# A decoder layer on eight cores: third group's sums moved in TensorE's order, the first scores' lead and the ends reordered

## The edit

The sums of the third group (S_ACC from acc) are issued at the end of their step, behind its last scores and output product, and no longer in its middle. In the cross attention the fourth transposition stands behind three value products instead of six. In the lead of the self attention the last query unit's rotation moves from VectorE to GpSimd (with a buffer of its own), the first value products are taken without the low weight parts, and the value products end one place sooner. SyncE issues the rows of the first maxima ahead of the second half's first queries and of the next key weights. After the cross attention the output products go in another order, one low part moves from VectorE to GpSimd, and the last normalisation of two layers has two small operations fewer.

```diff
+def small_count(layer, t):
+
+    return 4 * (QT * layer + t) - 2 * max(layer - 1, 0)
...
         def rotor(i):
 
-            return (O_ACC, S_ACC)[i % 2]
+            return prob[:, 2, 0] if i == UNITS - 1 else (O_ACC, S_ACC)[i % 2][:, :]
...
-            stack_first_keys(SELF, 0, range(2))
-            stack_queries(SELF, 0, range(2))
+            for a in range(2):
+                stack_first_keys(SELF, 0, (a,))
+                stack_queries(SELF, 0, (a,))
             stack_first_keys(SELF, 0, (2,))
             stack_queries(SELF, 0, (2,))
             sp.wait_ge(cos_done, UNITS // 2)
...
             stack_first_keys(SELF, 0, range(FIRST, NC))
             stack_queries(SELF, 0, range(FIRST, NC))
             stack_first_keys(SELF, 1, range(1))
+            max_rows(SELF, 0)
             stack_queries(SELF, 1, range(1))
             load_next_keys(0)
-            max_rows(SELF, 0)
             load_next_keys(1)
             stack_first_keys(SELF, 1, range(1, NC))
...
                     for c in range(pool_heads(g)):
+                        if g == 1 and c == pool_heads(g) - 1:
+                            scale_out(layer, 0)
                         pool.wait_ge(g_evac, GI["score", layer, KT * g + 2, c] + 1)
                         pool.wait_ge(acc_added, acc_count(q, 1, c))
                         pool.tensor_tensor(acc[:, c], acc[:, c], p_tile(layer, KT * g + 2)[:, c],
                                            ALU.add).then_inc(acc_added, 1)
-                        if g == ALL_ADDED or g == 1:
+                        if g == ALL_ADDED:
                             pool.wait_ge(acc_added, acc_count(q, 2, c))
-                    if g == 1:
-                        scale_out(layer, 0)
                     between(g)
...
+                    base, short = small_count(layer, t), layer > SELF and t == QT - 1
+                    if not short:
+                        pool.tensor_tensor(ln[:, t, 1:2], mv[:, t, 0:1], minus_one[:, :], ALU.mult).then_inc(ln_small, 1)
+                    pool.wait_ge(ln_small, base + 1)
                     pool.tensor_tensor(ln[:, t, 2:3], ln[:, t, 0:1], neg_half[:, :], ALU.pow).then_inc(ln_small, 1)
-                    pool.wait_ge(ln_small, 4 * n + 3)
+                    if short:
+                        continue
+                    pool.wait_ge(ln_small, base + 3)
                     pool.tensor_tensor(ln[:, t, 3:4], ln[:, t, 1:2], ln[:, t, 2:3], ALU.mult).then_inc(ln_small, 1)
...
-            split_low("v0", 1, 3)
+            split_low("v0", 1, 2)
             times_cos(7)
-            split_low("v0", 3, KT)
+            split_low("v0", 2, KT)
+            turned, last = rotor(UNITS - 1), UNITS - 1
+            pool.wait_ge(swapped, UNITS)
+            pool.tensor_tensor(turned, turned, tables[KT - 1][:, 1], ALU.mult).then_inc(last_sin, 1)
+            pool.wait_ge(last_sin, 1)
+            pool.wait_ge(cos_done, UNITS)
+            pool.tensor_tensor(turned, turned, work_of(SELF, last)[1], ALU.add).then_inc(last_turned, 1)
+            pool.wait_ge(part_hi_done, UNITS)
+            pool.tensor_tensor(parts_of(SELF, last)[1], turned, parts_of(SELF, last)[0], ALU.subtract).then_inc(last_split, 1)
             for k in range(KT):
                 pool.wait_ge(o0_hi, k + 1)
                 pool.tensor_tensor(w_lo[SLOT["o0"]][:, k], acc[:, k], w_hi[SLOT["o0"]][:, k],
                                    ALU.subtract).then_inc(o0_lo, 1)
 
             pool.wait_ge(o0_lo, KT)
+            pool.wait_ge(bo_hi, 1)
+            pool.tensor_tensor(o_raw[0:1, :].bitcast(F32R), o_raw[0:1, :], inv_sum[0:1, :],
+                               ALU.subtract).then_inc(bo_lo, 1)
...
+            pool.wait_ge(half_hi, 2)
+            pool.tensor_tensor(o_lo[:, NGRP - 1, HALVES[1]], inv_sum[:, HALVES[1]], o_hi[:, NGRP - 1, HALVES[1]],
+                               ALU.subtract).then_inc(half_split, 1)
...
+            split_tile("v0", 1)
+            unit(SELF, 7)
+            for k in range(2, KT):
                 split_tile("v0", k)
-            unit(SELF, 7)
             round_unit(6)
-            round_unit(7)
             value(SELF, 0)
             value(SELF, 1)
+            round_unit(7)
+            value(SELF, 2)
             act.wait_ge(o_raw_in, 16)
             for k in range(KT):
                 act.activation(w_hi[SLOT["o0"]][:, k], acc[:, k], ACT.Identity).then_inc(o0_hi, 1)
             act.wait_ge(bo_in, 16)
             act.wait_ge(ones_rows, 32)
             act.activation(inv_sum[0:1, :].bitcast(F32R), o_raw[0:1, :], ACT.Identity).then_inc(bo_hi, 1)
-            value(SELF, 2)
             value(SELF, 3)
...
-                if n < KT:
-                    split_tile("k1", n)
+                if n in (2, 3, 6, 7):
+                    split_tile("k1", n - 2 - 2 * (n > 3))
...
-            for i in range(UNITS):
+            for i in range(UNITS - 1):
                 swap(i)
                 if i >= 1:
                     low_unit(i - 1)
                 times_sin(i)
                 rotated(i)
+            swap(UNITS - 1)
             reduce(SELF, 0, 0)
-            low_unit(UNITS - 1)
+            low_unit(UNITS - 2)
             reduce(SELF, 0, 1)
-            def low_bias(s):
-
-                if s == NC:
-                    dve.wait_ge(bo_hi, 1)
-                    dve.tensor_tensor(o_raw[0:1, :].bitcast(F32R), o_raw[0:1, :], inv_sum[0:1, :],
-                                      ALU.subtract).then_inc(bo_lo, 1)
-
-            lead(SELF, low_bias, 1)
+            lead(SELF, 1)
...
             inverse_half(1)
-            low_half(1)
...
+            def value_order(layer, m):
+
+                if layer == CROSS or m >= 6 * KT:
+                    t, n = divmod(m, 3 * KT)
+                    k, part = divmod(n, 3)
+                    return t, n, k, part
+                if m < 4 * KT:
+                    t, n = divmod(m, 2 * KT)
+                    k, part = divmod(n, 2)
+                    return t, n, k, 2 * part
+                t, k = divmod(m - 4 * KT, KT)
+                return t, 2 * KT + k, k, 1
...
-                            if n > 4 and kt == 1:
+                            if n > 4 and kt == 1 and g < NGRP - 1:
                                 sum_rest(layer, g - 1).then_inc(s_full, 1)
...
+                    if g == NGRP - 1 and kt == 1:
+                        sum_rest(layer, g - 1).then_inc(s_full, 1)
                     if n == turn_step(NGRP - 1):
                         turn_max(layer, NGRP - 1)
-                for t in range(1 if layer else QT):
+                for t in range(2 if layer else QT):
                     out_products(layer, t, (NGRP - 2,))
 
             def lead(layer, first, fill):
...
-                done = [min(12 * KT, 8 * m if m < 3 else 16 + -(-32 * (m - 2) // (2 * LEAD - 2))) for m in (n, n + 1)]
+                done = [min(12 * KT, 8 * m if m < 3 else 16 + -(-32 * (m - 2) // (2 * LEAD - 3))) for m in (n, n + 1)]
...
-            value_products(CROSS, 0, 6)
+            value_products(CROSS, 0, 3)
             turn(CROSS, QT - 1)
-            value_products(CROSS, 6, 3 * KT)
+            value_products(CROSS, 3, 3 * KT)
...
-            out_products(CROSS, 0, (NGRP - 1,))
-            for t in range(1, QT):
-                out_products(CROSS, t, (NGRP - 2, NGRP - 1))
+            for g, tiles in ((NGRP - 1, (0, 1)), (NGRP - 2, (2, 3)), (NGRP - 1, (2, 3))):
+                for t in tiles:
+                    out_products(CROSS, t, (g,))
...
```

More of the change, by code:

```diff
@@ L220, in decoder @@
         part_hi_done, unit_split, unit_split_pool = sem("part_hi_done"), sem("unit_split"), sem("unit_split_pool")
+        last_sin, last_turned, last_split = sem("last_sin"), sem("last_turned"), sem("last_split")
         k_in, k_rest_in = [sem(f"k_in{a}") for a in range(NC)], [sem(f"k_rest_in{a}") for a in range(NC)]
@@ L315, in stack_keys @@
             def stack_keys(layer, blocks):
-                sp.wait_ge(unit_split, UNITS + KT if layer else UNITS - 1)
+                sp.wait_ge(unit_split, UNITS - 1 + KT if layer else UNITS - 1)
                 hi, lo = parts(layer, "k")
@@ L325, in stack_first_keys @@
             def stack_first_keys(layer, half, blocks=range(FIRST)):
-                sp.wait_ge(unit_split, UNITS + 2 * half + 2 if layer else KT * half + 3)
+                sp.wait_ge(unit_split, UNITS - 1 + 2 * half + 2 if layer else KT * half + 3)
                 hi, lo = parts(layer, "k")
@@ L339, in stack_queries @@
                 elif layer == CROSS:
-                    sp.wait_ge(unit_split, UNITS + CROSS_DVE)
+                    sp.wait_ge(unit_split, UNITS - 1 + CROSS_DVE)
+                elif half:
+                    sp.wait_ge(last_split, 1)
                 else:
-                    sp.wait_ge(unit_split, KT * half + KT)
+                    sp.wait_ge(unit_split, KT)
                 hi, lo = parts(layer, "q")
@@ L353, in stack_first_queries @@
                 for j in range(2):
```

(68 more changed lines are left out.)

## What the kernel has to compute

```
x = layernorm(x + self_attention(x))            # q, k, v = x @ W + b; rotary on q and k; 16 heads of 32
x = layernorm(x + cross_attention(x, context))  # q from x, k and v from the context; no biases
x = layernorm(x + ffn(x))
# attention: softmax(q k^T / sqrt(32)) v, heads joined, then the output product with W0 or Wo
# ffn: s = x @ Win + bin; h = relu(s[..., None] * W1 + b1); g = sum_h(h * W2) + b2; out = g @ Wout + bout
# x, context: 8 x 512 x 512 float32; weights 512 x 512; Win 512 x 64; W1 64 x 16
```

## Where the time went without the edit

| what | before |
|---|---|
| device time, median of 3 (lowest to highest) | 260.16 us (259.02 to 270.05) |
| profiled execution: its time, span of its slowest core (core 2) | 260.03 us, 258.2 us |
| spans of the eight cores | 253.1 to 258.2 us |
| mean granted TensorE clock, cores 0 to 7 | 0.999 0.984 0.985 0.999 0.980 0.991 0.991 0.991 |
| busy, share of span: PE, DVE, ACT, POOL | 93%, 71%, 56%, 56% |
| chain that ended last: PE, DVE, POOL, issue, DMA | 66%, 12%, 7%, 5%, 3% |

### Its profile

How to read it: one execution, slowest core, us unless ns; L and a number is a source line. 1 busy time by engine, 2 the same in 40 slices (tenths; PEclk the granted TensorE clock), 3 DMA queues, 4 the chain that set the end, 5 groups by cost and what they waited for, 6 DMA issues and landing times.

```text
span 258.2 us, 3619 instructions; the slowest of 8 cores (253.1 to 258.2 us)
## 1 busy us (share of the span) xinstructions
PE 241.3 (93%) x1200; PEld 149.4 (58%) x1200; DVE 184.3 (71%) x266; ACT 144.9 (56%) x268; POOL 145.2 (56%) x159
## 2 busy tenths in 40 slices
PE   7989979994999999999999999999999998999991
PEld 7868758642444444444887788754444443558850
DVE  2479899962568889865696148878588799367853
ACT  3556644283556668653587235198577675725623
POOL 2099872536809988460078018109999884507254
PEclk9999999998699999999999999999999999999999
DMA  6997899693410040019518459783000000000004
GB/s 143 297 334 250 190 208 272 173 218 91 94 32 1 4 162 3 3 16 354 203 81 195 110 118 206 189 189 97 3 2 3 1 5 0 0 3 3 0 0 162
DMA packets 12266, 28.50 MB, mean 110 GB/s; under 512 B 4437, under 2 KB 4695, under 8 KB 11480
## 3 DMA queue, kind: packets, MB, share of 16 engines
q1 hardware_dynamic: 12248, 28.28, 40.9%
HBM read 14.44 MB, written 1.05 MB: 60 GB/s over the span
## 4 chain that ended last, share of the span: by engine, by line
PE 66%; DVE 12%; POOL 7%; issue 5%; DMA 3%; ACT 3%; SPq 2%; DVEq 0%; ACTq 0%; POOLq 0%
PE g L1432 12%; PE x L1310 10%; PE o_acc L1336 10%; PE g L1270 8%; PE g L1290 6%; PE x L1391 6%; PE s_acc L1352 6%; DMA k_stack<-prob 3%; PE x L1276 3%; DVE acc L1011 2%; SPq L332 2%; POOL w_lo L600 2%; PE x L1549 2%; POOL inv_sum L512 1%; PE x L1536 1%
## 5 line engine op out<-in xcount | busy, mean ns | idle before, releaser
L954 DVE TENSOR_REDUCE neg_max<-x 128x2 f32<-128x1024 f32 x64 | 75.7, 1215 | 18.6 <-PE x L1310 18.5
L736 ACT ACTIVATE prob<-g 128x512 f32<-128x512 f32 x112 | 60.9, 596 | 36.1 <-PE g L1432 31.8
L1432 PE MATMUL g<-q_stack,k_stack 98*128 98x512 f32 x128 | 48.7, 450 | 5.3 <-ACT prob L736 4.0
L1432 PEld LDWEIGHTS g<-q_stack,k_stack 98*128 98x128 f32 x128 | 22.4, 193 | 41.6 <-ACT prob L736 25.2
L1310 PE MATMUL x<-k_stack,q_stack 96*128 96x512 f32 x128 | 39.2, 409 | 0.1
L528 POOL TENSOR_TENSOR acc<-res,prob 128x512 f32<-128x512 f32 x16 | 21.6, 1368 | 18.9 <-PE s_acc L1352 11.8
L528 POOL TENSOR_TENSOR acc<-prob 128x512 f32<-128x512 f32 x16 | 21.6, 1373 | 17.2 <-ACT prob L736 11.6
L1336 PE MATMUL o_acc<-prob,values 128*32 128x512 f32 x224 | 30.7, 620 | 0.2
L1310 PEld LDWEIGHTS x<-k_stack,q_stack 96*128 96x128 f32 x128 | 23.9, 193 | 7.1 <-DVE neg_max L954 1.3
L540 POOL TENSOR_TENSOR acc<-acc,prob 128x512 f32<-128x512 f32 x18 | 24.2, 1359 | 3.0 <-ACT prob L736 2.2
L559 POOL TENSOR_TENSOR ln<-bn_mv,eps 128x1 f32<-128x1 f32 x12 | 3.1, 259 | 31.4 <-DVE bn_mv L1045 31.4
(11 more groups left out here) (186 smaller groups left out, 447.5 us busy)
## 6 DMA issues: line engine op xcount, KB each, us to landing
k_stack<-prob SPq DMA_DIRECT2D x42, 128.0 KB, 2.4
q_stack<-o_hi SPq DMA_DIRECT2D x16, 128.0 KB, 2.7
q_stack<-acc SPq DMA_DIRECT2D x14, 128.0 KB, 2.3
prob<-xT SPq DMA_DIRECT2D x4, 256.0 KB, 5.9
prob<-a_wq SPq DMA_DIRECT2D x4, 256.0 KB, 9.3
acc<-rotary SPq DMA_DIRECT2D x2, 512.0 KB, 8.5
res<-rotary SPq DMA_DIRECT2D x2, 512.0 KB, 11.6
raw<-a_wv SPq DMA_DIRECT2D x1, 1024.0 KB, 10.4
```

What stands on the lines that cost most here:

```text
L736: act.activation(p_tile(layer, n)[:, c], G[i % NG][:, :], ACT.Exp, scale=SCALE).then_inc(g_evac, 1)
L954: dve.reduce_max(neg_max[:, a % 2, col:col + 2], X[n % NX][:, :].rearrange("p (t k) -> p t k", t=2), AX.X, negate=True).then_inc(x_done, 1)
L1432: pe.matmul(g_bank(("score", layer, n, c))[:, :], k_stack[0:98, slot, P * kt:P * kt + P], q_stack[0:98, slot, :], start=True, stop=True).t ...
```

## Timing with the edit

The edit cost 1.2% of the run time.

| what | before | after |
|---|---|---|
| device time, median | 259.84 us (5 runs) | 262.27 us (5 runs) |
| ratio after to before, 95% interval | | 1.0123 (1.0077 to 1.017) |
| profiled execution: its time, span of its slowest core | 260.03 us, 258.2 us (core 2) | 261.79 us, 260.0 us (core 0) |
| median of the eight cores' spans | 255.2 us | 259.05 us |
| mean granted TensorE clock, cores 0 to 7 | 0.980 to 0.999 | 0.975 to 0.981 |

The kernel became slower by 1.2%, clear of its noise. Every ratio in this document is over the fast executions alone, without those in which one die ran at a visibly lower clock or which took over 1.5% more than the fastest, so it is not the quotient of the two medians. The median core lost 3.85 us, the slowest 1.8 us: before, the cores differed by 5.1 us, and now they differ by 2.4 us and all stand about where the slowest stood.

The account below looks back on a forecast made before the run. TensorE was taken to bound the kernel, busy 241.3 of 258.2 us. Terms -1.0 (late sums), -0.7 (end) and -0.3 (part of the lead) sum to -2.0 us, from 260.2 to 258.2 us; range 253.5 to 261.5 us.

Parts of the forecast that it names:

- The landing of the last key copy is unchanged within 1.5 us: Self attention's third step: the last key copy, which ScalarE's overwriting of old key parts awaits, lands unchanged within 1.5 us.
- emptier queue: Key copies of the self attention: an emptier queue and maxima about 1 us earlier give back some of 2.4 us.
- price for the issues: SyncE, ahead of the key copies: three query copies and a weight load now behind the maxima, four issues or 2.4 us.
- The lead's gain would turn into a longer wait: Self attention's lead: 1.3 us saved on low weight parts turns into a longer third-step stall; only 0.3 us counted as gain.
- The clock "stays": Behind the third step's stall: granted clock of 0.91 over the next 34 us, 3.1 us of lost clock, stays.
- -1.0 us for the late sums: Third group's sums: two waits for VectorE's last addition, 1.0 us, vanish; later sums have two steps of slack.
- -0.7 us at the end: Kernel's end: last low part's wait 0.3 us, VectorE's work to GpSimd 0.4, shorter last normalisation 0.2; together -0.7 by estimate.
- The way it could end on the other side: 262.5 us, if four later issues delay the last key copy by 2.4 us and cores with clock 0.999 drop too.

## Afterwards

### Why the prediction was wrong

It said 258.2 us, 2 us faster, and the kernel took 262.27 us, outside its range. **The main cause of the slowdown is the new order of SyncE's copies.** With the old order alone put back, the changed kernel took 259.4 us, ratio 0.9978 instead of 1.0123; with the new order and the four roundings of ScalarE that go with it put into the old kernel it took 264.91 us, ratio 1.017. A second, smaller cause is the self attention's late sums: they are shown to cost 1.55 us in their stretch, but not in the time, as the kernel took 262.68 us with them alone put back. With both undone it took 257.47 us, ratio 0.9937.

- **"The landing of the last key copy is unchanged within 1.5 us" is the step that failed.** The prediction saw that three query copies and a load now stood behind the maxima, and let earlier maxima and an emptier queue pay for them. The last key copy landed at 62.84 us in the mean of eight cores, and at 60.6 us before (seven cores, as it ended no wait on the eighth): +2.2 us, although the maxima were 1.9 us earlier. On the very core whose rows the prediction used (core 2) it was +0.9 us, inside its 1.5 us, so what it took from one core did not hold for the others. Its price for the issues, 2.4 us, came out: with maxima 1.9 us earlier the key copies were issued from 0.5 us later (core 1). What it had wrong was the relief.
- **The emptier queue gave nothing back; it was lost transfer.** On core 1 SyncE waits 4 us for the maxima in both kernels, and the DMA engines, which had work throughout 46 to 48 us before (share 1.05), stood at 0.28 there after. The shares from 44 to 58 us, in the mean of the cores, go with the landing: 1.03 with the old order in the changed kernel, where the wait for the keys was gone on seven of eight cores; 0.95 and a landing at 60.6 us before; 0.86 and 62.8 us after; 0.70 and 64.8 us with the new order alone in the old kernel. This is not shown core by core: on core 3 the share stayed at 1.04 after the change, and the copy still landed 2.5 us later, at 61.99 us. Why is not known.
- A wait ahead of a copy holds up every copy listed behind it: on core 1 SyncE issued nothing for 3.9 us in the changed kernel while it waited for the maxima. The Trainium skill ("DMA: Bandwidth & Descriptors", "Anatomy of one DMA — SWDGE (gpsimd) path") says that DMA engines do not wait on semaphores, and that the issuing sequencer does the waiting before it hands the transfer on. The trace agrees, by these 3.9 us.
- **The lead's gain would turn into a longer wait: right in kind, too small in size.** It counted 1.3 us for it. The maxima came 1.9 us earlier and TensorE reached its wait in the third step about 3 us earlier, and the wait grew from 2.5 to 8.0 us on one core (core 1) and from 3.7 us on the slowest core before to 7.4 us on the slowest after, as the later landing came on top.
- **The clock "stays": right for the slowest core, wrong for others.** TensorE's transpositions of the maxima, four in each attention, are the marks here. Before, four of eight cores ran from the second to the third in 14.7 us, with a granted clock of 1.00 from 63 to 97 us, and four took 16.0 to 16.6 us. After, every core took 15.4 to 17.1 us. So on the slowest core before, the lower clock cost about 1.9 us in that stretch (16.6 against 14.7 us), less than the 3.1 us put down for it. On core 1 after the change TensorE stood idle from 56.5 us, and its granted clock was 1.00 from 56 to 58, 0.88 from 58 to 60 and 0.50 from 60 to 66 us. The level of 0.50 is 1.2 GHz of 2.4 GHz. The Trainium skill ("TensorE: Matmul & The Clock Gate", "What's actually happening") names these two levels and says that an idle array is at the lower one; the trace agrees, as the clock fell to 0.50 while TensorE stood idle. With 28 small products put into the wait the granted clock from 63 to 97 us was 1.00 and that stretch took 14.7 us on six of eight cores, but the kernel still took 263.29 us, so a gain in time from the clock was not shown.
- **"-1.0 us for the late sums": half right, half turned round.** In the cross attention the stretch from the last transposition of maxima to the last sums became 0.76 us shorter. In the self attention TensorE's wait, 0.2 us, vanished too, but GpSimd's first addition of the fourth group waits for these sums, the loads of x and of the value weights wait for GpSimd, and the normalisation waits for the weights. The stretch from the fourth transposition of maxima to the fifth became 1.65 us longer. With the self attention's sums put back in their old place it was 66.90 us, against 68.45 us, and 66.80 us before the change. The prediction looked only at the slack of what reads the sums, and not at who may not begin before they are taken.
- **"-0.7 us at the end": somewhat less.** From the last sums on, the kernel is 0.44 us shorter. The three parts that were named for it (0.3, 0.4 and 0.2 us) add up to 0.9 us, and why 0.7 was taken was not said.
- **The way it could end on the other side was the way it ended:** 262.5 us was named, by four issues that delay the key copies and by cores whose clock drops as well. The range stopped short of it, at 261.5 us. The way is right. That the number fits as well is in part luck, as it was made of the four issues alone, without the gains of 2 us and without the cost of the late sums.
- The differences of the stretches, medians over the cores (lead -1.9, first to second transposition +4.6, second to third +0.7, fourth to fifth +1.65, to the last sums -0.76, end -0.44; in us: -1.9 + 4.6 + 0.7 + 1.65 - 0.76 - 0.44), add up to +3.85 us, the difference of the median spans, 255.2 and 259.05 us. The slowest core before had had the latest landing and the lower clock already, and the slowest core's span rose by only 1.8 us in the profiled executions.

### What to carry to other kernels

When the engine that issues the copies has to wait for something, look at how much independent transfer it has handed on before that wait: here 0.9 MB moved from before to behind it cost 4 us of the median core's span (259.05 against 255.0 us) and 2.9 us of the median time. But a small urgent transfer issued behind that bulk arrives late, so both ends have to be priced. And before an operation is moved back because its reader has slack, look for everyone who waits for it to be done before they may overwrite its input: a saved wait of 0.2 us in one attention cost 1.65 us through three other engines.

### What the runs showed of the hardware

- Bulk ahead of a small copy delays it: with the old order put back into the changed kernel, two copies of 8 KB issued from 46.3 us on landed 4.8 to 5.0 us after their issue and let TensorE start only at 51.9 us, as three copies of 128 KB and a load of 512 KB stood in the queues ahead of them (core 1). In the changed kernel, issued ahead of these at 46.2 us, they landed in 1.8 to 2.1 us and caused no wait on that core. On cores 3 and 4 they still took 5.2 and 4.3 us; there the DMA share was 1.02 and 1.06 from 46 to 48 us, against 0.28 on core 1.
- Nine key copies took 5.48 us to issue on core 1 before (0.61 us each) and 6.51 us after; one single issue took 1.51 us in its chain after the change, from 54.14 us on, while the DMA share was 1.04.
- A 128x128 float32 identity product takes two rows and 0.226 us of TensorE at a granted clock of 1.00 (56 of them, 12.67 us).
- With TensorE's wait filled by 28 products, cores 5 and 6 ended at 256.7 and 256.1 us and cores 0 and 1 at 261.7 and 261.0 us, in one execution of one program. Two stretches set them apart: from the sixth to the seventh transposition of maxima 15.3 and 14.8 us against 19.4 and 18.8 us, and from the fourth to the fifth 66.9 and 67.0 us against 68.5 and 68.8 us. The mean granted clocks were 0.998 and 0.995 against 0.990 and 0.993.
